# Two of eight score chunks begin from norm rows that ScalarE writes into PSUM, and the search keeps two buffers for A

## The diff under test

The chunks 3 and 7 of every tile lose their two norm matmuls. Instead ScalarE copies the row -sq/2, held in SBUF in full float32 on all 128 partitions, into the chunk's PSUM buffer right behind the eviction of the chunk two before, and the six products add to it. The row goes through a third line of the scratch and comes back as two broadcast loads of 512 KB each. The place in SBUF for it is the third buffer of A: during the search A's blocks go through two buffers, and the third is given back when the last score is evicted.

```diff
+    slot_of, slot_old, slot_no, had, uses = [], [], [], {}, [0] * SLOTS
+    for k in range(len(chunks)):
+        e = CHE - CH1
+        slot_of.append(k % SLOTS if k < CH1 else (k - CH1) % 2 if k < CHE else (2, e % 2, 1 - e % 2)[(k - CHE) % SLOTS])
+        slot_old.append(had.get(slot_of[k]))
+        had[slot_of[k]] = k
+        uses[slot_of[k]] += 1
+        slot_no.append(uses[slot_of[k]])
+
+    BEGUN = [3, 7]
...
+        sq_whole = term[:, 3, :]
+        begin = {c: a_nat[2][:, 2 * n:2 * n + 2, :].rearrange("p t n -> p (t n)") for n, c in enumerate(BEGUN)}
...
             def load_a(k):
                 phase, b, c = chunks[k]
-                if k >= SLOTS:
-                    old = k - SLOTS
+                old = slot_old[k]
+                if k == CHE:
+                    sp.wait_ge(sc_done, NT * JC)
...
-            for k in range(CH1, CH1 + SLOTS):
+            for k in range(CH1, CH1 + 2):
                 load_a(k)
...
+            sp.wait_ge(sqw_done, 1)
+            sp.dma_start(sq_dram[2, :].rearrange("(t p) -> t p", p=P), sq_whole[0:NT, :]).then_inc(sqw_out, 16)
...
+            sp.wait_ge(sqw_out, 16)
+            sp.wait_ge(lo_done, lo_no[G1 - 1])
+            for c in BEGUN:
+                sp.dma_start(begin[c], sq_dram[2, c * JW:(c + 1) * JW].partition_broadcast(P)).then_inc(begin_in, 16)
...
             def after_early(g):
                 if g % 2 == 1:
-                    load_a(g // 2 + SLOTS)
+                    load_a(g // 2 + 2)
+                if g == GE - 1:
+                    load_a(CHE + 2)
...
+            def begin_scores(i, c):
+                n = BEGUN.index(c)
+                act.wait_ge(sc_done, i * JC + c - 1)
+                act.wait_ge(begin_in, 16 * len(BEGUN))
+                nc.scalar.activation(t_ps[c % 2][:, :, :].rearrange("p a n -> p (a n)"), begin[c], ACT.Copy).then_inc(begun, 1)
...
+            act.wait_ge(term_done, NB)
+            nc.scalar.activation(sq_whole, h_ps[:, 0, :], ACT.Copy, scale=-0.5).then_inc(sqw_done, 1)
...
                     evac_scores(i, c)
+                    if c + 2 in BEGUN:
+                        begin_scores(i, c + 2)
...
             def products(i, c):
-                wait(pe, sc_done, i * JC + c - 1)
+                begins = c in BEGUN
+                if begins:
+                    pe.wait_ge(begun, i * len(BEGUN) + BEGUN.index(c) + 1)
+                else:
+                    wait(pe, sc_done, i * JC + c - 1)
                 for h in range(JW // IB):
                     o = t_ps[c % 2][:, h, :]
                     n = c * (JW // IB) + h
                     hi, lo = z_hi[:, n * IB:(n + 1) * IB], z_lo[:, n * IB:(n + 1) * IB]
                     zi_hi, zi_lo = z_hi[:, i * P:(i + 1) * P], z_lo[:, i * P:(i + 1) * P]
-                    nc.tensor.matmul(o, zi_hi, hi, start=True, stop=False)
-                    nc.tensor.matmul(o, zi_hi, lo, start=False, stop=False)
-                    nc.tensor.matmul(o, zi_lo, hi, start=False, stop=False)
+                    nc.tensor.matmul(o, zi_hi, hi, start=not begins, stop=False, skip_group_check=begins)
+                    nc.tensor.matmul(o, zi_hi, lo, start=False, stop=False, skip_group_check=begins)
+                    done = nc.tensor.matmul(o, zi_lo, hi, start=False, stop=begins, skip_group_check=begins)
+                if begins:
+                    done.then_inc(gr_done, 1)
...
             norms(1)
             for c in range(2, JC):
                 products(0, c)
-                norms(c)
+                if c not in BEGUN:
+                    norms(c)
             for i in range(1, NT):
                 for c in range(JC):
                     products(i, c)
-                    norms(c)
+                    if c not in BEGUN:
+                        norms(c)
                     for g in early_at.get((i, c), []):
                         early(g)
...
```

More of the change, by code:

```diff
@@ L112, in bass_adj_resnorm_d2 @@
     v3_dram = nc.dram_tensor("v3_scratch", (N, F), f32, kind="Internal").ap()
-    sq_dram = nc.dram_tensor("sq_scratch", (2, N), f32, kind="Internal").ap()
+    sq_dram = nc.dram_tensor("sq_scratch", (3, N), f32, kind="Internal").ap()
     u1_dram = nc.dram_tensor("u1_scratch", (NB, P, IB), f32, kind="Internal").ap()
@@ L219, in bass_adj_resnorm_d2 @@
         picked = sem("picked")
+        sqw_done, sqw_out, begin_in, begun = sem("sqw_done"), sem("sqw_out"), sem("begin_in"), sem("begun")
         gr_done, sc_done, topk = sem("gr_done"), sem("sc_done"), sem("topk")
@@ L235, in load_a @@
                 phase, b, c = chunks[k]
-                if k >= SLOTS:
-                    old = k - SLOTS
+                old = slot_old[k]
+                if k == CHE:
+                    sp.wait_ge(sc_done, NT * JC)
+                if old is not None:
                     if natural[old]:
@@ L245, in load_a @@
                 if natural[k]:
-                    sp.dma_start(a_nat[k % SLOTS][:, :, :],
-                                 rows(adj, b)[:, :, c * IB:(c + 1) * IB]).then_inc(a_in[k % SLOTS], 16)
+                    sp.dma_start(a_nat[slot_of[k]][:, :, :],
+                                 rows(adj, b)[:, :, c * IB:(c + 1) * IB]).then_inc(a_in[slot_of[k]], 16)
                 else:
@@ L251, in load_a @@
                         sp.wait_ge(at_out[n % ATS], 16 * (n // ATS + 1))
-                    sp.dma_start(a_nat[k % SLOTS][:, :, :], at_dram[b * NB + c]).then_inc(a_in[k % SLOTS], 16)
+                    sp.dma_start(a_nat[slot_of[k]][:, :, :], at_dram[b * NB + c]).then_inc(a_in[slot_of[k]], 16)
             def load_x(b):
@@ L321, in _ @@
             sp.dma_start(sq_dram[1, :].rearrange("(t p) -> t p", p=P), sq_lo[0:NT, :].bitcast(f32)).then_inc(sq_out, 16)
+            sp.wait_ge(sqw_done, 1)
+            sp.dma_start(sq_dram[2, :].rearrange("(t p) -> t p", p=P), sq_whole[0:NT, :]).then_inc(sqw_out, 16)
             sp.wait_ge(sq_out, 32)
             sp.wait_ge(picked, 1)
-            sp.dma_start(sq_rows[0:2 * NB, :].bitcast(f32), sq_dram.rearrange("h (b n) -> (h b) n", n=IB)).then_inc(sq_in, 16)
+            sp.dma_start(sq_rows[0:2 * NB, :].bitcast(f32), sq_dram[0:2, :].rearrange("h (b n) -> (h b) n", n=IB)).then_inc(sq_in, 16)
+            sp.wait_ge(sqw_out, 16)
+            sp.wait_ge(lo_done, lo_no[G1 - 1])
+            for c in BEGUN:
+                sp.dma_start(begin[c], sq_dram[2, c * JW:(c + 1) * JW].partition_broadcast(P)).then_inc(begin_in, 16)
             def load_x1_tile(i):
@@ L439, in fold_rows @@
             def fold_rows(k):
-                pool.wait_ge(a_in[k % SLOTS], 16 * (k // SLOTS + 1))
+                pool.wait_ge(a_in[slot_of[k]], 16 * slot_no[k])
                 wait(pool, rs_done, k - 1)
-                nc.gpsimd.tensor_tensor(fold[k % 2][:, :, :], a_nat[k % SLOTS][:, :, 0:IB // 2],
-                                        a_nat[k % SLOTS][:, :, IB // 2:IB], ALU.add).then_inc(folded, 1)
+                nc.gpsimd.tensor_tensor(fold[k % 2][:, :, :], a_nat[slot_of[k]][:, :, 0:IB // 2],
+                                        a_nat[slot_of[k]][:, :, IB // 2:IB], ALU.add).then_inc(folded, 1)
             def find_d(b):
@@ L503, in evac_lo @@
                 pool.wait_ge(hi_done, g + 1)
-                nc.gpsimd.tensor_tensor(a_lo[split_of[g]][:, :, :], a_nat[g // 2 % SLOTS][:, 2 * (g % 2):2 * (g % 2) + 2, :],
+                nc.gpsimd.tensor_tensor(a_lo[split_of[g]][:, :, :], a_nat[slot_of[g // 2]][:, 2 * (g % 2):2 * (g % 2) + 2, :],
                                         a_hi[split_of[g]][:, :, :], ALU.subtract).then_inc(lop_done, 1)
@@ L576, in evac_hi @@
                 else:
-                    act.wait_ge(a_in[k % SLOTS], 16 * (k // SLOTS + 1))
-                    src = a_nat[k % SLOTS][:, 2 * (g % 2):2 * (g % 2) + 2, :]
+                    act.wait_ge(a_in[slot_of[k]], 16 * slot_no[k])
+                    src = a_nat[slot_of[k]][:, 2 * (g % 2):2 * (g % 2) + 2, :]
                 nc.scalar.activation(a_hi[split_of[g]][:, :, :], src, ACT.Copy).then_inc(hi_done, 1)
@@ L689, in scale_x1 @@
                 wait(act, velo_done, min(i - 1, LATE[0] * TI))
+                if i == 1:
+                    act.wait_ge(sqw_out, 16)
                 nc.scalar.activation(v3_t[i % 2], x1_t[i % 2], ACT.Copy, scale=d_all[:, i:i + 1]).then_inc(v3_done, 1)
+            def begin_scores(i, c):
[3 more added lines that the diff above has]
+                nc.scalar.activation(t_ps[c % 2][:, :, :].rearrange("p a n -> p (a n)"), begin[c], ACT.Copy).then_inc(begun, 1)
             def evac_scores(i, c):
@@ L758, in evac_lo @@
                 dve.wait_ge(hi_done, g + 1)
-                src = t_ps[trs[g] % 2][:, :, :] if natural[k] else a_nat[k % SLOTS][:, 2 * (g % 2):2 * (g % 2) + 2, :]
+                src = t_ps[trs[g] % 2][:, :, :] if natural[k] else a_nat[slot_of[k]][:, 2 * (g % 2):2 * (g % 2) + 2, :]
                 nc.vector.tensor_tensor(a_lo[split_of[g]][:, :, :], src, a_hi[split_of[g]][:, :, :],
@@ L979, in transposes @@
```

(4 more changed lines are left out.)

## What the kernel has to compute

```python
def lap_mul(A, x):
    d = 1.0 / jnp.sqrt(jnp.sum(A, axis=-1))
    return d[:, None] * (A @ (d[:, None] * x))

# layer 0: A' = alpha * A with 1 - alpha added on the diagonal
x = layernorm(x + relu((inv_deg[:, None] * A_prime @ x) @ W.T + b))
# layer 1
z = leaky_relu(lap_mul(A, x) @ W1 + b1, negative_slope=0.1)
sq = jnp.sum(z * z, axis=-1)
d2 = jnp.maximum(sq[:, None] + sq[None, :] - 2.0 * (z @ z.T), 0.0)
S = jnp.exp(-jnp.sqrt(d2 + 1e-10) / 2.0)
S = jnp.where(ranks < 4, S, 0.0)          # the four largest of each row
out = lap_mul(S + A, x) @ W2 + b2
x = layernorm(x + out)
```

## Where the time went without the edit

| what | before |
|---|---|
| median of 3 runs | 3994.98 us (3992.04 to 4004.82) |
| the profiled execution | 4000.56 us, span 3998.8 us |
| TensorE busy (matmul) | 3752.4 us, 94% |
| VectorE busy | 2887.4 us, 72% |
| ScalarE busy | 2495.0 us, 62% |
| GpSimd busy | 2072.9 us, 52% |
| the products of the search (three lines) | x1024 each, 390 to 393 ns shown for one |
| DMA | 262 GB/s over the span |

### Profiler output for the unedited kernel

How to read it: one execution, slowest core, us unless ns; L and a number is a source line. 1 busy time by engine, 2 the same in 40 slices (tenths; PEclk the granted TensorE clock), 3 DMA queues, 4 the chain that set the end, 5 groups by cost and what they waited for, 6 DMA issues and landing times.

```text
span 3998.8 us, 50211 instructions
## 1 busy us (share of the span) xinstructions
PE 3752.4 (94%) x18498; PEld 3070.1 (77%) x18498; DVE 2887.4 (72%) x2322; ACT 2495.0 (62%) x2899; POOL 2072.9 (52%) x1503
## 2 busy tenths in 40 slices
PE   6889999999999999999998999999999999967887
PEld 5677788888888888777767888888888888846665
DVE  5776777666666655788869987777777777756766
ACT  5666666666665555677765676776666666643343
POOL 3444444444333333100001568888888887868886
PEclk9999999999999999999999999999999999988888
DMA  9999999999999999898970345555544444467776
GB/s 334 357 375 357 376 362 367 351 343 343 328 330 323 311 303 301 314 335 328 344 276 6 136 149 179 179 180 178 175 170 163 169 174 164 169 239 260 271 269 205
DMA packets 359315, 1049.01 MB, mean 262 GB/s; under 512 B 29184, under 2 KB 81792, under 8 KB 308896
## 3 DMA queue, kind: packets, MB, share of 16 engines
q1 hardware_dynamic: 277152, 760.55, 57.0%
q10 hardware_dynamic: 73728, 268.47, 17.0%
q0 software_dynamic: 8192, 16.79, 1.3%
HBM read 739.71 MB, written 305.99 MB: 262 GB/s over the span
## 4 chain that ended last, share of the span: by engine, by line
PE 67%; DMA 10%; POOL 9%; DVE 6%; issue 4%; ACT 3%; SPq 0%; POOLq 0%; DVEq 0%; ACTq 0%
PE t_ps L989 10%; PE acc L1003 9%; PE acc L1005 9%; PE acc L1004 9%; POOL sc L553 8%; PE t_ps L1108 5%; PE t_ps L1101 5%; PE t_ps L1103 5%; PE t_ps L1102 5%; DMA a_nat<-in_adj_dram 4%; DMA a_nat<-at_scratch 3%; DVE a_lo L760 3%; PE x_ps L1013 3%; PE x_ps L1011 3%; PE x_ps L1012 3%
## 5 line engine op out<-in xcount | busy, mean ns | idle before, releaser
L579 ACT ACTIVATE a_hi<-a_nat 128x1024 fp32r<-128x1024 f32 x784 | 827.8, 1060 | 508.1 <-PE acc L1005 404.0
L442 POOL TENSOR_TENSOR fold<-a_nat 128x1024 f32<-128x1024 f32 x256 | 617.1, 2410 | 977.9 <-DVE rparts L766 954.1
L760 DVE TENSOR_TENSOR a_lo<-t_ps,a_hi 128x1024 fp32r<-128x1024 f32 x512 | 624.9, 1222 | 547.9 <-ACT a_hi L579 547.5
L504 POOL TENSOR_TENSOR a_lo<-a_nat,a_hi 128x1024 fp32r<-128x1024 f32 x342 | 821.9, 2405 | 246.4 <-ACT a_hi L579 246.0
L1003 PE MATMUL acc<-a_hi,v_hi 128*128 128x512 f32 x1888 | 816.7, 433 | 101.6 <-DVE a_lo L760 95.5
L585 ACT ACTIVATE a_t<-t_ps 128x1024 f32<-128x1024 f32 x512 | 526.0, 1027 | 580.3 <-PE t_ps L989 406.6
L945 DVE MAX8 rparts<-sc 128x8 f32<-128x8192 f32 x64 | 556.4, 8693 | 311.1 <-ACT sc L696 311.1
L1005 PE MATMUL acc<-a_lo,v_hi 128*128 128x512 f32 x1888 | 754.6, 400 | 0.0
L1004 PE MATMUL acc<-a_hi,v_lo 128*128 128x512 f32 x1888 | 750.3, 397 | 0.0
L696 ACT ACTIVATE sc<-t_ps 128x1024 f32<-128x1024 f32 x512 | 525.5, 1028 | 341.6 <-PE t_ps L1108 320.2
L760 DVE TENSOR_TENSOR a_lo<-a_nat,a_hi 128x1024 fp32r<-128x1024 f32 x442 | 535.8, 1220 | 123.7 <-ACT a_hi L579 118.6
(11 more groups left out here) (107 smaller groups left out, 4705.8 us busy)
## 6 DMA issues: line engine op xcount, KB each, us to landing
a_nat<-at_scratch SPq DMA_DIRECT2D x392, 1024.0 KB, 4.9
a_nat<-in_adj_dram SPq DMA_DIRECT2D x256, 1024.0 KB, 9.7
at_scratch<-a_t ACTq DMA_DIRECT2D x512, 512.0 KB, 7.0
u_scratch<-u_sb SPq DMA_DIRECT2D x95, 256.0 KB, 2.3
y<-u_scratch SPq DMA_DIRECT2D x64, 256.0 KB, 2.7
term<-in_x_dram SPq DMA_DIRECT2D x16, 256.0 KB, 10.6
x_scratch<-y SPq DMA_DIRECT2D x16, 256.0 KB, 9.5
term<-x_scratch SPq DMA_DIRECT2D x64, 64.0 KB, 1.8
```

Source lines behind the costliest of these rows:

```text
L442: nc.gpsimd.tensor_tensor(fold[k % 2][:, :, :], a_nat[k % SLOTS][:, :, 0:IB // 2], a_nat[k % SLOTS][:, :, IB // 2:IB], ALU.add).then_inc(f ...
L504: nc.gpsimd.tensor_tensor(a_lo[split_of[g]][:, :, :], a_nat[g // 2 % SLOTS][:, 2 * (g % 2):2 * (g % 2) + 2, :], a_hi[split_of[g]][:, :, :] ...
L579: nc.scalar.activation(a_hi[split_of[g]][:, :, :], src, ACT.Copy).then_inc(hi_done, 1)
L760: nc.vector.tensor_tensor(a_lo[split_of[g]][:, :, :], src, a_hi[split_of[g]][:, :, :], ALU.subtract).then_inc(lo_done, 1)
```

## Timing with the edit

Faster: a run takes 1.1% less time than it did.

The kernel takes 3951.18 us, median of four runs (3942.83 to 3961.17), against 3996.43 us (3992.04 to 4004.82): 45 us less. The ratio is 0.9885, with a 95% interval of 0.9855 to 0.9915, which is a gain of 34 to 58 us. The total alone is thus too coarse to judge terms of a few us.

A forecast was written before the change was run, and what follows sets the result against it. TensorE was taken to bound the search from the eighth of 64 tiles on, VectorE before. 52 us of removed matmuls less 7 us of stalls and 8 us for buffers, first tile and tail gave 37 us: 3958 us, range 3943 to 3983.

The forecast's parts named there:

- The forecast gain of 52 us: In the search's 57 TensorE-bound tiles: four norm matmuls fewer per tile, 4 x 0.229 = 0.92 us, together 52 us.
- The copies fit on ScalarE and do not hold up the chunk's products: In the search: ScalarE 70% busy; eviction and copy chain about 2.4 us against 3.2 us of other TensorE work, no stall.
- 5 to 10 us of small stalls: In the search: copies push A's next split by about 0.5 us, costing 5 to 10 us; 7 in the sum.
- the length of the chain after it: In the search: split, subtraction on GpSimd and waits take about 4.7 us, against 4.58 us until the block is wanted.
- 8 us for the two buffers, a later first tile and the tail: Thin load margin in the search (5.6 us against 4.8 us), later first tile and tail behind the search: 8 us lost.
- The strongest case against: Small transfers delay some 160 search loads, each stopping TensorE 0.6 us: 96 us lost, kernel about 4039 us; slower 0.08.
- The forecast of 37 us: Whole kernel: net gain of 37 us, from 52 - 7 - 8; faster was given 0.80.

## Afterwards

### Why the prediction was right, and which term was too large

The main cause of the gain is that TensorE, which has no idle time from the eighth tile of the search on, runs 256 matmuls fewer. With the norm matmuls of two chunks left out, three buffers kept and nothing put in their place, the search took 1361.6 us instead of 1414.0: 52.4 us less. With one of the two chunks changed it was 26.5 us shorter, at 1387.5 us, about half of that. With the two buffers and all norm matmuls it took 1413.8 us, as before.

- **The forecast gain of 52 us: right.** It took the distance between two starts (200 us over 874 matmuls, 0.229 us), four matmuls per tile, and only the 57 of 64 tiles in which TensorE and not VectorE is the limit. Measured 52.4 us. The shown duration of a matmul, 0.39 us, would have given 89 us, and all 64 tiles 59 us. That the first tiles gain nothing is seen in VectorE's search of the first and the eighth tile (first two lines before, last two after): 121.75 us lie between them in both kernels. The gain is in the 56 intervals behind the eighth (51.2 us with the norms left out) and in the first row of scores, for which VectorE has to wait (1.2 us).

```profile
2104.91 8.70 DVE L945 MAX8 rparts<-sc 128x8 f32<-128x8192 f32 x1 [18.66 <-ACT sc L696]
...
2226.66 8.68 DVE L945 MAX8 rparts<-sc 128x8 f32<-128x8192 f32 x1
...
2094.51 8.69 DVE L981 MAX8 rparts<-sc 128x8 f32<-128x8192 f32 x1 [19.92 <-ACT sc L728]
...
2216.26 8.67 DVE L981 MAX8 rparts<-sc 128x8 f32<-128x8192 f32 x1
```

- **The copies fit on ScalarE and do not hold up the chunk's products: right.** The copy took 1.03 us as assumed. In the chunk shown it is over 2.3 us before TensorE wants the buffer, and from 2240 us on no matmul of the kernel after waited for a copy.
- **5 to 10 us of small stalls, 7 in the sum, because the copy pushes the next split of A: the step that failed, in size.** The copies cost 1.1 us: 1362.7 us of search with copies and three buffers, against 1361.6 us without any copy (or up to 1.9 us, since the run without copies lost 0.8 us by itself, at a lower granted clock). The push was near: 0.5 us was assumed, and the split started 0.83 us after the old block instead of 0.20 us. Wrong was the length of the chain after it, set at 4.7 us against 4.58 us until TensorE wants the block. The timeline of a chunk begun by a copy shows 4.35 us (from 2911.34, where the old block ends, to 2915.69, where the subtraction does) against 4.55 us (to 2915.89, where TensorE takes the block). Some 0.3 us of waits were counted that aren't there. The timeline of the kernel before already adds up to less: 3.76 us from the old block's end to the end of the subtraction (2908.37 to 2912.13), which makes 4.3 us with a push of 0.5 us. Which wait was counted too much isn't on record; GpSimd's 0.78 us of idle time before the subtraction, which overlaps with the split, would fit. Over the whole search TensorE's matmuls waited 0.5 us for subtractions in the kernel after, and as long in the run without copies: there are no stalls of this kind. A chain that is near its limit should not be given a sum of stalls without an addition at the trace's own starts.
- **8 us for the two buffers, a later first tile and the tail: right in size.** The first tile has to wait for the row: ScalarE sat 1.69 us before its first copy, until the broadcast load landed, and the first row of scores was complete 21.6 us after the first product, where it took 20.2 us before and 19.8 us with copies that need no such load (1.8 us). Behind the search the three executions with two buffers took 505.1, 506.3 and 507.8 us, the three with three buffers 500.1, 501.8 and 502.7 us: about 5 us. With the 1.8 us that is 6.8 of the 8.
- **The strongest case against, that late loads starve the splits in the search: it did not happen.** With the two buffers and all norm matmuls the search took 1413.8 us, as before.

Late loads do occur in the search. The waits of the kernel after, from 2072.9 to 3437.5 us (who waited for whom: us in total, times, longest):

```profile
ACT a_hi L603 <- PE acc L1041: 75.0, 227, 0.9
...
PEld t_ps L1141 <- ACT t_ps L722: 10.4, 14, 2.0
...
ACT a_hi L603 <- DMA a_nat<-at_scratch: 8.6, 7, 2.0
PE t_ps L1141 <- ACT t_ps L722: 5.0, 10, 1.5
...
PE acc L1039 <- POOL a_lo L528: 0.5, 2, 0.3
```

And of the run without norm matmuls and without copies, from 2115 to 3457 us:

```profile
PE acc L1004 <- POOL a_lo L505: 0.5, 2, 0.3
```

ScalarE waited seven times for a load, but TensorE was idle for 0.6 us in all between 2400 and 3400 us: the split works two blocks ahead, and one late split is made up before its block is wanted. TensorE's matmuls waited 5.0 us for copies (their weight loads 10.4 us, which overlap with it), all before 2240 us, in the first tiles: beyond the first row of scores VectorE is the limit there, and they cost nothing.

In the tail, where blocks of A follow each other without scores between them and still go through the two buffers, there is no such room. ScalarE's timeline of the kernel after:

```profile
3445.10 1.06 ACT L603 ACTIVATE a_hi<-a_nat 128x1024 fp32r<-128x1024 f32 x1 [3.51 <-DMA a_nat<-at_scratch]
...
3451.56 1.06 ACT L603 ACTIVATE a_hi<-a_nat 128x1024 fp32r<-128x1024 f32 x1 [3.39 <-DMA a_nat<-at_scratch]
...
3458.11 1.06 ACT L603 ACTIVATE a_hi<-a_nat 128x1024 fp32r<-128x1024 f32 x1 [2.35 <-DMA a_nat<-at_scratch]
...
3484.26 1.06 ACT L603 ACTIVATE a_hi<-a_nat 128x1024 fp32r<-128x1024 f32 x1 [2.18 <-DMA a_nat<-at_scratch]
```

Between the last search and the first gather of the last layer the splits waited 14.0 us for loads in seven places, and in the kernel before not at all. That stretch took 63.4 us against 58.1 us. The other executions bear it out. The two more with two buffers had 16.4 and 15.4 us of such waits and took 63.5 and 63.9 us; the two more with three buffers had 0.4 us and none and took 61.8 and 59.1 us. TensorE's matmuls waited 23.5 to 24.4 us for split blocks in this stretch with two buffers, and 21.0 to 21.3 us with three. So some 3 of the 5 us are TensorE's waits for late blocks, and they come where the loads come late. The rest is open: the granted clock differs too in this stretch (0.94, 0.91 and 0.89 in the three executions that took 58.1, 59.1 and 61.8 us).

The sum of what was measured: 52.4 - 1.1 - 1.8 - 5 = 44.5 us, against 45 us between the medians. The forecast of 37 us is short of it by 5.9 us of stalls that weren't there and 1.2 us of the price of the buffers. That the sum meets the medians so closely owes something to chance: against 4001.72 us, the median of the 13 executions of the kernel before that were timed with the experiments, the gain would be 50.5 us. The terms are known from the stretches, each from one profiled execution, and not from the total.

### What to carry to other kernels

Where an engine shows no idle time over a whole stretch, one instruction fewer is worth the distance between two of its starts, times its count in the tiles in which that engine is the limit, and in no others. Work can be moved from it to another engine even into the chain of a shared buffer, if the end of the moved work comes before the neighbour's work is through; add that chain up at the trace's starts, and then trust it. A buffer borrowed from the loads can cost nothing where other work paces the loads, as in this search, and show its price in the next stretch that has no pace, as in this tail, so cut the span into stretches before looking at the total.

For a copy into PSUM that matmuls add to, the Trainium skill, "PSUM — Partial Sum Buffer", section "The four PSUM rules", gives a condition: such a write neither sets nor clears the mark of a written element, and a matmul without the start flag adds where the mark stands, as it does after any matmul has written the element, and overwrites where an earlier matmul with the start flag has left it clear. The section calls 0 the only start value that is safe either way. Here chunk c - 2 has gone through the same PSUM buffer with matmuls before every copy. No row here shows the mark itself.

### What the runs showed of the hardware

A stream of 128x512 matmuls, each with a weight load of its own, ran at 0.229 us from start to start at the full granted clock (1.00; 874 in 200 us in the kernel before). The Trainium skill, "TensorE: Matmul & The Clock Gate", section "Wait — 56ns, not 53.3ns?", gives 215.7 ns from start to start for back-to-back matmuls of that length at the 2.4 GHz level; the measurement is 6% more, and it decides here. ScalarE's copy of 128x1024 floats took 1.03 us from SBUF into PSUM, as long as the eviction from PSUM to SBUF.
